# The quantiser's clamp fused into the rounding addition, and the clamped rounder made by a bf16 copy on ScalarE

### Which function is being tuned?

```python
def _mx_dequant(t):                       # blocks of 32 along the row
    blocks = t.reshape(rows, feat // 32, 32)
    scales = max(max|blocks| / 448, 1e-30)
    q = (blocks / scales).astype(float8_e4m3fn).astype(float32)
    return (q * scales).reshape(rows, feat)

gate, up = mx_linear(x, gate_w), mx_linear(x, up_w)
out = mx_linear(silu(gate) * up, down_w)  # mx_linear quantises both operands
```

### Which lines change?

The clamp leaves VectorE as an instruction of its own: the rounding addition takes the unclamped rounder and computes max(rounder, minimum) + value at once. GpSimd needs the clamped rounder for its subtraction; ScalarE now makes it by copying the rounded sum to bf16 over the unclamped one, at the head of the next slot, and GpSimd waits for this copy in place of the sum. The block maxima stay in the SBUF tile they were in.

```diff
-            def rounder(n):
+            def round_(n):
                 dve.wait_ge(abs_ready, n + 1)
-                dve.tensor_scalar(A[:, n % NA], A[:, n % NA], ROUNDER_MIN, None, ALU.max).then_inc(rounder_ready, 1)
-
-            def round_(n):
-                dve.wait_ge(rounder_ready, n + 1)
-                dve.tensor_tensor(source(n), values_bank(n)[:], A[:, n % NA], ALU.add).then_inc(rounded, 1)
+                dve.scalar_tensor_tensor(out=source(n), in0=A[:, n % NA], scalar=ROUNDER_MIN, in1=values_bank(n)[:],
+                                         op0=ALU.max, op1=ALU.add).then_inc(rounded, 1)
...
-                if now is not None:
-                    rounder(now)
...
-                pool.wait_ge(rounded, n + 1)
+                pool.wait_ge(rounder_ready, n + 1)
                 pool.tensor_tensor(v, v, A[:, n % NA], ALU.subtract).then_inc(unrounded, 1)
...
+            def rounder(n):
+                act.wait_ge(rounded, n + 1)
+                act.activation(A[:, n % NA], source(n), ACT.Copy).then_inc(rounder_ready, 1)
...
             def slot(s):          # on ScalarE
+                if s - 1 in item_at:
+                    rounder(item_at[s - 1])
                 if s - TURN_LAG in item_at:
                     high(item_at[s - TURN_LAG])
```

More of the change, by code:

```diff
@@ L758, in _ @@
             low(last_w)
-            rounder(hidden_of[0])
             round_(hidden_of[0])
@@ L764, in _ @@
             low(hidden_of[0])
-            rounder(hidden_of[1])
             round_(hidden_of[1])
@@ L769, in _ @@
             low(hidden_of[1])
-            rounder(hidden_of[2])
             round_(hidden_of[2])
@@ L794, in _ @@
             quantise(LATE[3])
-            rounder(hidden_of[3])
             round_(hidden_of[3])
@@ L1172, in _ @@
                 silu(LATE[q])
+                rounder(hidden_of[q - 1])
                 fp4_high(q - 1)
@@ L1176, in _ @@
             silu(LATE[3])
+            rounder(hidden_of[2])
             high(hidden_of[2])
@@ L1180, in _ @@
             absolute(hidden_of[3])
+            rounder(hidden_of[3])
             x3_high(0)
```

### What does the profiler show before the change?

The page is one execution under the profiler, slowest core; times in us unless marked ns, Lnnn a source line. Parts: engine busy times, 40 slices in busy tenths (PEclk is TensorE's granted clock), DMA queues, the critical chain, the costliest instruction groups (busy, mean ns, idle before and its releaser), DMA issues. The chain is left out here.

```text
span 422.2 us, 5051 instructions; the slowest of 8 cores (417.1 to 422.2 us)
## 1 busy us (share of the span) xinstructions
PE 321.4 (76%) x1408; PEld 241.1 (57%) x1408; DVE 374.1 (89%) x710; ACT 197.7 (47%) x346; POOL 267.7 (63%) x271
## 2 busy tenths in 40 slices
PE   0879768975887778777877787986647977888893
PEld 0767547643565556555655566865535755566672
DVE  2899988889999999999999998979788799999944
ACT  2677574433444344444434442411516566565642
POOL 2698447477778776878677876336466435445542
PEclk9989986898999999999999999988688989899898
DMA  7729111101116311211121000110001021111002
GB/s 187 235 57 267 51 50 28 50 25 49 53 50 165 125 50 50 76 50 50 52 75 49 29 1 0 33 31 0 0 2 31 1 56 39 32 31 31 2 1 99
DMA packets 15188, 23.89 MB, mean 57 GB/s; under 512 B 2101, under 2 KB 5941, under 8 KB 15160
## 3 DMA queue, kind: packets, MB, share of 16 engines
q1 hardware_dynamic: 15160, 23.57, 19.0%
HBM read 22.51 MB, written 1.05 MB: 56 GB/s over the span
## 5 line engine op out<-in xcount | busy, mean ns | idle before, releaser
L864 POOL TENSOR_TENSOR w_tiles<-w_tiles,rounders 128x512 f32<-128x512 f32 x48 | 60.9, 1270 | 33.2 <-DVE w_tiles L560 33.2
L1280 PE MATMUL bank<-identity,w_tiles 128*128 128x128 f32 x192 | 32.2, 292 | 43.0 <-POOL w_tiles L866 42.4
L1064 ACT ACTIVATE mx_weights_hi<-bank 128x512 fp32r<-128x512 f32 x48 | 28.7, 597 | 75.0 <-PE bank L1280 75.0
L1280 PEld LDWEIGHTS bank<-identity,w_tiles 128*128 128x128 f32 x192 | 21.8, 146 | 61.3 <-POOL w_tiles L866 59.0
L65 PE MATMUL bank<-mx_weights_hi,xT_hi 128*128 128x512 f32 x128 | 55.5, 433 | 0.0
L866 POOL TENSOR_TENSOR w_tiles<-w_tiles,mx_scales 128x512 f32<-128x512 f32 x48 | 51.0, 1063 | 3.8
L65 PE MATMUL bank<-mx_weights_hi,xT_lo 128*128 128x512 f32 x128 | 51.3, 401 | 0.0
L65 PE MATMUL bank<-mx_weights_lo,xT_hi 128*128 128x512 f32 x128 | 51.3, 401 | 0.0
L892 POOL TENSOR_TENSOR up_sums<-up_sums,up_parts 128x512 f32<-128x512 f32 (+1 forms) x28 | 33.5, 1198 | 25.8 <-DVE up_sums L669 18.1
L1051 ACT ACTIVATE rounders<-bank 128x512 bf16<-128x512 f32 x68 | 40.5, 596 | 15.4 <-DVE bank L551 15.2
L65 PE MATMUL bank<-mx_weights_hi,hT_hi 128*128 128x512 f32 x96 | 41.3, 430 | 6.4 <-DVE hT_lo L565 5.1
(11 more groups left out here) (157 smaller groups left out, 841.3 us busy)
## 6 DMA issues: line engine op xcount, KB each, us to landing
w_tiles<-in_w_tiles SPq DMA_DIRECT2D x48, 256.0 KB, 2.7
fp_words<-in_fp_packed SPq DMA_DIRECT2D x11, 192.0 KB, 2.4
fp_scales_bc<-in_fp_down_scales SPq DMA_DIRECT2D x11, 128.0 KB, 3.3
x_residual<-in_x SPq DMA_DIRECT2D x2, 512.0 KB, 6.7
ctx_tiles<-in_ctx SPq DMA_DIRECT2D x2, 512.0 KB, 9.0
ctx_transposed<-in_ctxT SPq DMA_DIRECT2D x2, 512.0 KB, 10.4
W_inT_sb<-in_W_inT SPq DMA_DIRECT2D x1, 1024.0 KB
W_outT_sb<-in_W_outT SPq DMA_DIRECT2D x1, 1024.0 KB
```

The source lines that it names most:

```text
L864: pool.tensor_tensor(v, v, A[:, n % NA], ALU.subtract).then_inc(unrounded, 1)
L1064: act.activation(parts(n)[0], pT[:].rearrange("p (k i) -> p k i", i=P), ACT.Copy).then_inc(hi_ready, 1)
L1280: mm = pe.matmul(target[:, k * P:(k + 1) * P], src[:, k * P:(k + 1) * P], ident[:], is_transpose=True, start=k == 0 or not more, stop=k == ...
```

### How long did it take before?

| what | before |
|---|---|
| time, median | 424.77 us |
| span of the profiled execution, slowest core | 422.2 us |
| DVE busy | 374.1 us (89%) |
| PE busy | 321.4 us (76%) |
| POOL busy | 267.7 us (63%) |
| ACT busy | 197.7 us (47%) |
| L556, the clamp, 68 times | 29.5 us, mean 435 ns, shortest 273 ns |
| L541, the scales (128x16), 68 times | 39.3 us, mean 578 ns, shortest 153 ns |
| L1051, f32 to bf16 on ACT, 128x512, 68 times | 40.5 us, mean 596 ns |
| POOL idle before L864 of weight tiles, released by DVE L560 | 33.2 us |
| L560, weight tiles | 48 times, first at 16.5 us, last at 253.1 us |

### What was predicted before the run?

The prediction took a ring of VectorE and GpSimd, 3.35 us a slot, as the bound. Saving 0.1 to 0.2 us in 60 slots, 6 to 12 us, less 1 to 2 us given back, it forecast 418 us, range 406 to 437.

### What happened to the run time?

Slower: a run takes 1.2% more time than it did.

The changed kernel takes 429.38 us (median of 4 runs, 429.17 to 431.05) against 424.88 us for the kernel before on the same chip: a ratio of 1.0121, 95% interval 1.0098 to 1.0145. It is slower by about 1.2%, although VectorE has lost work.

What follows compares the result with a forecast made beforehand.

Steps and rivals of the forecast that it cites:

- What held up VectorE: In each slot, the small scaling, 0.16 us when free, took 0.69 us, ending just when GpSimd's 1.05 us instruction did.
- some 0.15 us: Clamp's removal from the last link of each slot's 3.35 us ring, before the next rounding sum: some 0.15 us less.
- Alternating slots: In 60 slots, short (2.85 us) and long (3.85 us) ones alternate, about 3.35 us mean: 6 to 12 us less.
- the give-back: Last four hidden items and the busier ScalarE return 1 to 2 us of the 6 to 12 us gain.
- The price of the copy: Between rounding sum and GpSimd's subtraction in each slot: 0.60 us for the ScalarE copy plus about 0.05 us hand-over.
- The way to a slower kernel that was named: Small scaling misses its gap before GpSimd's scaling in nearly every slot: 0.3 us more in 60 slots, about 442 us.
- the two ways that were worked out: Slots alternate between short and long, giving 418 us; or small scaling misses its gap nearly everywhere, giving about 442 us.

### Why was the prediction wrong?

**Main cause.** Removing the clamp alone, with no copy anywhere, brought the kernel from 424.2 to 409.6 us; the copies that replace it on ScalarE put 19.8 us back, to 429.4 us. Of that, 5.7 us fell in the 35 steady slots and 3.5 us in the eleven before them: in the steady slots the copy waits for nothing but its rounding sum, and still GpSimd's subtraction starts 1.4 us after that sum in most of them, 0.7 to 1.0 us before. What turned the gain that was left into a loss are the copies of two places. Beside attention they stand behind the exponentials in ScalarE's in-order queue, and for one late hidden item the copy stands behind a SiLU that waits for TensorE. With that one copy moved ahead of the SiLU the kernel took 426.2 us, with the ten attention items put back to the clamp 425.3 us, and with both 421.4 us, 0.7% under the kernel before. That the attention copies lose by their place, and not by their own 0.6 us, is read from the timeline and was not tested by a run.

**What held up VectorE: right.** The prediction read the long scaling instruction on 128x16 elements (0.16 us when free, 0.69 us beside GpSimd) as a hold-up until GpSimd's instruction ends. In the changed kernel it took 0.17 us when it came before GpSimd's scaling and 0.84 us when it came 0.25 us after its start. The Trainium skill, "SBUF — State Buffer", section "Who interferes with whom", says that a `tensor_scalar` of VectorE can enter a mode that shares a port pair with GpSimd, and that the second to issue is blocked until the first ends; the trace agrees, in the 0.17 and 0.84 us. What the prediction left out is that the clamp was held in the same way: it counted some 0.15 us for it, but in 12 of 68 items the clamp took 1.14 to 1.15 us where 0.28 us was usual, and with neither clamp nor copy a steady slot was 0.27 us shorter.

**Alternating slots: right in the steady stretch, but over fewer slots.** The prediction expected short slots of 2.85 us and long ones of 3.85 us, 3.35 us in the mean, 0.1 to 0.2 us less in each of 60. In the steady stretch most are 2.83 and 3.90 to 3.95 us, 3.39 us in the mean, and 35 slots gained 3.9 us, 0.11 us each. With the 1.0 us of the three late items that is some 5 us in 38 slots, where 6 to 12 us in 60 were forecast. The eleven slots before the steady ones lost 2.0 us in place of gaining. There some long slots reached 4.5 to 4.6 us: in one of them VectorE waited 1.65 us for a tile that TensorE, at its lower clock, had transposed late, and in one it sat idle for 0.87 us before the maxima of a hidden item, waiting for GpSimd's product.

**The step that failed: the give-back.** The prediction allowed 1 to 2 us for "the last four hidden items and the busier ScalarE". It was 7.0 us in two places: 3.7 us beside attention, where eight of ten copies started 1.36 us or more after the rounding sum and the small scalings of eleven items lasted 9.15 us together (4.56 before), and 3.3 us at one late item, whose copy came 6.5 us after its sum. Both could be seen beforehand: in the kernel before, the exponentials' high part that the copy now stands behind started 0.77 us after its sum (43.88 and 43.11 us), and the SiLU 7.09 us after (285.17 and 278.08 us). The price of the copy was taken from its own duration (0.60 us; measured 0.63), and no term stood for its wait for its turn in the queue. Nor can 60 slots gain without most of the first eleven items, which lost.

**The way to a slower kernel that was named** (the scaling misses its gap in nearly every slot, 442 us) is not what happened: the steady slots gained. That 429.4 us lies inside the range of 406 to 437 us is luck: neither of the two ways that were worked out leads there.

**Open.** The stretch after the last sum, in which only the last item's copy is new, is 124.0 us in the median against 122.7; within one execution its cores differ by 2.1 to 2.2 us in either kernel, and no run was made to isolate it. In the changed kernel the two short cores (122.0 and 122.5 us) are those with the higher granted clock there, 0.92 and 0.91 against 0.88 to 0.89. That item's subtraction started 1.43 us after its sum on the slowest core, 0.77 us before the change, so the copy's delay can be part of it. Whether the lower clock in the eleven early slots follows from the change was not tested either.

### What carries over to other kernels?

Work that is moved to an engine with idle time costs its latency and its turn in that engine's queue, stage by stage: ask which instruction stands ahead of it, and what that one waits for. VectorE's busy time fell by 17 us here while the kernel became slower. The Trainium skill, "Perfetto Trace Analysis", section "Optimizing Scalar/DVE Operations", says that moving work to ScalarE may make sense when VectorE is saturated; here that holds with the clamp left on VectorE beside attention and one copy moved ahead of a SiLU (421.4 us), and not with the copy in every item as first placed (429.4 us), both against 424 to 425 us.

### What did the runs show of the hardware?

- A 1.05 us instruction of GpSimd can hold up a small instruction of VectorE for most of its length or not at all, by less than half a microsecond of arrival: the small scaling took 0.17 us when it started 0.19 us before GpSimd's scaling and 0.84 us when it started 0.25 us after it.
- An instruction that escapes can pass the hold-up on to the next one: before, a scaling of 0.16 us was followed by a clamp of 1.14 us, and the slot took 3.65 us. Without the clamp, slots as short as 2.83 us came with the copies and of 2.70 us without them, where 3.35 us was the shortest usual spacing before.
- GpSimd's subtraction of 128x512 elements took 1.54 to 1.55 us in the 12 slots of the kernel before in which VectorE's multiplication beside it took its second input, the scale inverses, from SBUF as well, and 1.15 to 1.17 us in most others.
- The copy from f32 in SBUF to bf16 took 629 ns for 128x512 elements, the like ScalarE instruction that reads PSUM 591 ns.
